# Layer 1 of a packed four-layer graph network: edge sum in one pass over high and low halves, row one-hots from a distance, leaky relu and residual on GpSimd

## The chip, the cores and the metric

One core of a Trainium2 chip runs the whole program. The metric is device time in microseconds (us), the median over timed runs of the same kernel. Engine names in the rows: PE is TensorE's matmul, PEld its weight load, DVE is VectorE, ACT is ScalarE, POOL is GpSimd, SP is SyncE (SPq marks the DMAs that its queue issues).

## The reference, cut to what matters

64 graphs of 128 nodes with 128 features go through four layers, each followed by a residual and a layer norm. `adj` holds ones for edges (about one in sixteen, and the diagonal). The change lies in layer 1, an attention over edges with 8 heads of 16 features:

```
g_l = (h @ W_l.T).reshape(b, n, H, F)
g_r = (h @ W_r.T).reshape(b, n, H, F)
g_sum = g_r[:, :, None, :, :] + g_l[:, None, :, :, :]
e = einsum('bijhf,f->bijh', leaky_relu(g_sum, 0.2), w_attn)
e = where(mask == 0, -inf, e)
a = softmax(e, axis=2)
attn_res = einsum('bijh,bjhf->bihf', a, g_r)
out = leaky_relu(attn_res.reshape(b, n, H * F), 0.2)
x = layernorm(x + out)
```

## The kernel before, in words

Layer 1 doesn't work on 128 x 128 pairs but on the edges of a graph, packed into `ECAP` = 1280 columns (10 tiles of 128). For each graph three one-hot matrices of 128 x 1280 are made: SI (which row an edge belongs to), SJ (which column) and SIT (SI transposed, by tiles). They are written to DRAM for layer 2, and layer 1 reads SJ and SIT back from there 14 steps later.

All five engines run the same sequence of steps (`every_step`, L416), one graph a step, each engine with its own program in its own order, and semaphores between them. In step n:
- **PE** gathers the sums g_r + g_l of graph n for each edge (`gather`, three chunks of 512, 512 and 256 columns, L506 to L509); sums the weighted edge values of an older graph into its 128 rows (the edge sum, `O`, L771, ten plain f32 matmuls, each of them two passes in the trace); gathers g_r rows to the edges of graph m = n - LAG with LAG = 14 (`S`, L796, 30 matmuls into three banks); adds marks and scores (L756, L749); transposes and projects the next graph (L807, L823); numbers columns (L481) and transposes SI (L491). The second bank of `S` is the one that the edge sum used, so L794 waits for `os_ok`, the copy of the edge sum by ACT.
- **ACT** does the scaled copies of the leaky relu for three chunks (`slope`, L851), once in eight steps a copy of 1280 scores (`es`, L869), the copy `os` of the edge sum (L874), the attention columns of `wt` (L883), once in eight steps an Exp, then copies for the next graph, and the first half of a row one-hot (`start_rows`, L448, 1280 columns).
- **DVE** numbers rows (L436, L440), takes the max of the leaky relu (`bend`, L928, chunks 0 and 1), then in steps with n mod 8 from 0 to 5 one long operation of the softmax (L948 to L970), then weights the gathered rows (`wt`, L979, three operations), then a part of the end of four graphs (`finished`, `joined`, `centred`: L986 to L1003 and L514, L516), then the third `bend`, SJ (L476), the low halves of the projection (L467) and the row one-hot SI (L457).
- **POOL** splits g_r of graph n into three bf16 pieces (L716 to L724, five operations), and raises `piece_ok`. It does nothing else here.
- **SP** issues every DMA from one queue, in order. In its step N: adjacency of graph N in; SI of graph N-2 out; SJ of graph N-3 out (L683); a wait for `piece_ok` of graph N-3 (L684) and the pieces out (L685); SIT out (L687); then for m = N - LAG - 2 the loads SJl, grl and SITl (L697 to L699), behind a wait for the edge sum of two graphs earlier. PE needs SJl and grl of that m in its step N-2, at `S` (L786, L787). ACT waits for `piece_ok` of the graph before, ahead of L903.

Numbers 0 to 63 of n run through all of it; n from 64 on (the tail) has only the edge work of the last 14 graphs. Steps -1 to 13 have no edge sum and no `S`.

Of the kernel before, what the change touches and what calls it, by code (L numbers as in the profile page):

```python
# [11 lines left out]
P = 128  # L12
# [340 lines left out]
def prepare(nc, e):  # L353
# [3 lines left out]
    with c:  # L357
# [8 lines left out]
        with nc.Block() as block:  # L366
            @block.gpsimd
            def _(pool):
# [4 lines left out]
                                   base=0, pattern=[[1, P]], channel_multiplier=-1).then_inc(mask_ok, 1)  # L373

# [7 lines left out]
            def _(v):  # L382
# [3 lines left out]
                q.add(v.tensor_scalar(e.unfirst[:, :], bank[:, 0:B], -1.0, None, ALU.mult))  # L386
# [3 lines left out]
                q.add(v.tensor_tensor(e.end[:, :], e.first[:, :], e.deg[:, :], ALU.add))  # L390
# [3 lines left out]
                q.add(v.tensor_tensor(e.general[:, :], worst[:, 0:1], worst[:, 1:2], ALU.max))  # L394
                q.wait()
# [133 lines left out]
def layer1_packed(nc, e):  # L529
# [6 lines left out]
    with c:  # L536
# [15 lines left out]
        s.after = sb("after", [P, ECAP], BF16)  # L552
# [6 lines left out]
        SITl = sb("SITl", [P, 2, TILES, P])  # L559
# [15 lines left out]
        wt = sb("wt", [P, 2, TILES, W])  # L575
        os = sb("os", [P, 2, Q, W])
# [54 lines left out]
        def summed(n, inner):  # L631
            return inner or LAG < n <= B + LAG
# [28 lines left out]
        with nc.Block() as block:  # L661
            @block.sync
            def _(sp):
                def step(K, pos, inner):
# [41 lines left out]
            def _(pool):  # L706
# [20 lines left out]
            def _(pe):  # L727
# [6 lines left out]
                def step(K, pos, inner):  # L734
                    n = 8 * K + pos
                    g, m, o = n + 1, n - LAG, n - LAG - 1
                    mb, ob = (pos - LAG) % 2, (pos - LAG - 1) % 2
# [26 lines left out]
                    if O:  # L764
                        pe.wait_ge(w_ok, 3 * o + 3)
                        pe.wait_ge(wa_ok, o + 1)
# [3 lines left out]
                        for j in range(TILES):  # L770
                            d = pe.matmul(ring[1][:, 0:W], SITl[:, ob, j, :], wt[:, ob, j, :],  # L771
# [61 lines left out]
                every_step(pe, step, LAG + 6)  # L833

            @block.scalar
            def _(act):
# [3 lines left out]
                def step(K, pos, inner):  # L840
                    n = 8 * K + pos
                    g, m, o = n + 1, n - LAG, n - LAG - 1
# [22 lines left out]
                    if soft(n, 0):  # L865
# [1289 lines left out]
```

## Time and profile before

| | before |
|---|---|
| median of 3 runs (lowest to highest) | 1443.3 us (1441.15 to 1445.49) |
| span of the profiled execution | 1440.6 us |
| PE busy | 1335.4 us, 93% of the span |
| DVE busy | 1150.7 us, 80% |
| ACT busy | 923.1 us, 64% |
| POOL busy | 321.7 us, 22% |
| mean DMA rate | 258 GB/s |

The trace holds one execution, and its span is 2.7 us under the median of the timed runs. Layer 1 runs from 128 us to 890 us of the span. Busy time counts an engine as busy while any of its instructions runs; a row of the timeline merges neighbouring instructions of one line and gives start, length, engine, line, operation and their count, and in brackets the idle time before it and what ended that.

### The profile page before, as it was taken

To read this page: it belongs to the slowest core of one execution; us is meant where nothing else is said; L and a number is where in the kernel's file an instruction comes from. 1 tells how busy PE (TensorE), PEld (TensorE's weight loads), DVE (VectorE), ACT (ScalarE), POOL (GpSimd) and SP (SyncE) were. 2 spreads that over 40 slices of the span, in tenths; PEclk is the share of its full clock that TensorE was granted. 3 is DMA by queue.
4 is the path that set the end of the run, shared out by engine and by line. 5 is a ranking of instruction groups with operands and counts; after the bars stand their busy time and mean duration, and the time that the engine had idled before them with its cause. 6 is when DMAs were issued, how large, how long until landed. Compare 5 with 4: busy or idle time off the path is not lost. (4 is left out here: it accounts for less than half of the span.)

```text
span 1440.6 us, 29223 instructions
## 1 busy us (share of the span) xinstructions
PE 1335.4 (93%) x9775; PEld 1117.2 (78%) x9834; DVE 1150.7 (80%) x2223; ACT 923.1 (64%) x2474; POOL 321.7 (22%) x579
## 2 busy tenths in 40 slices
PE   7984999999999999999999975999999999999867
PEld 6873666888888888888888874888888888888766
DVE  5875788787888878788787644698989898999967
ACT  5763666555555555555655212788888888888745
POOL 2012443233222232222322000000100010001176
PEclk9997999999999999999999998999999999999979
DMA  5302768988888888888888774987888788877244
GB/s 148 90 23 87 275 259 308 340 315 304 322 323 313 322 299 325 320 311 322 299 325 317 263 256 168 364 285 268 272 276 275 269 273 276 277 267 269 88 118 118
DMA packets 137592, 371.92 MB, mean 258 GB/s; under 512 B 12896, under 2 KB 71904, under 8 KB 137440
## 3 DMA queue, kind: packets, MB, share of 16 engines
q1 hardware_dynamic: 137440, 370.00, 72.6%
q8 instruction: 82, 1.34, 0.4%
q14 instruction: 70, 0.57, 0.1%
HBM read 233.64 MB, written 136.31 MB: 257 GB/s over the span
## 5 line engine op out<-in xcount | busy, mean ns | idle before, releaser
L1159 PE MATMUL wide<-W2c,c_h 128*128 128x128 f32 x1280 | 174.4, 275 | 3.1 <-issue 0.2
L749 PE MATMUL wide<-b_vv,put_w 128*128 128x512 f32 (+1 forms) x384 | 170.4, 525 | 4.2 <-DVE b_vv L928 4.0
L1159 PEld LDWEIGHTS wide<-W2c,c_h 128*128 128x128 f32 x1280 | 170.9, 194 | 3.4
L771 PE MATMUL bank<-b_wt,b_SITl 128*128 128x136 f32 x1280 | 160.1, 280 | 11.3 <-DVE b_wt L979 11.3
L771 PEld LDWEIGHTS bank<-b_wt,b_SITl 128*128 128x128 f32 x1280 | 156.4, 190 | 17.8 <-DVE b_wt L979 13.7
L979 DVE TENSOR_TENSOR b_wt<-bank,b_aT 128x512 f32<-128x512 f32 (+1 forms) x192 | 103.7, 596 | 77.7 <-PE bank L796 77.4
L928 DVE TENSOR_TENSOR b_vv<-duo,b_vv 128x512 f32<-128x512 f32 (+1 forms) x192 | 109.4, 597 | 55.1 <-ACT b_vv L851 54.3
L1289 DVE TENSOR_REDUCE c_var<-c_ysq 128x4 f32<-128x512 f32 (+1 forms) x192 | 113.4, 591 | 46.7 <-ACT c_ysq L1218 46.6
L1130 POOL TENSOR_SCALAR c_bb<-bet,deg 128x128 f32<-128x128 f32 x64 | 50.5, 806 | 416.9 <-DVE c_res L1349 416.9
L851 ACT ACTIVATE b_vv<-duo 128x512 f32<-128x512 f32 (+1 forms) x192 | 101.1, 526 | 48.2 <-PE duo L509 48.1
L1211 ACT ACTIVATE c_h<-bank,b1c 128x512 f32<-128x512 f32 (+1 forms) x192 | 118.8, 619 | 14.2 <-PE bank L1149 11.0
L1299 DVE TENSOR_TENSOR c_z<-wide,c_var 128x512 f32<-128x512 f32 (+1 forms) x192 | 115.7, 602 | 6.6
L796 PE MATMUL bank<-b_grl,b_SJl 128*128 128x128 bf16 x1920 | 117.6, 219 | 3.0 <-issue 1.4
L716 POOL CAST b_grp<-b_grs 128x128 bf16<-128x128 f32 x64 | 18.8, 293 | 450.0 <-ACT b_grs L903 450.0
L796 PEld LDWEIGHTS bank<-b_grl,b_SJl 128*128 128x128 bf16 x1920 | 112.1, 98 | 8.7 <-issue 6.1
L1306 DVE TENSOR_TENSOR c_zz<-c_z,c_zz 128x512 fp32r<-128x512 f32 (+1 forms) x192 | 113.7, 593 | 0.0
L1218 ACT ACTIVATE c_ysq<-wide 128x512 f32<-128x512 f32 (+1 forms) x192 | 99.0, 515 | 20.4 <-PE wide L1159 19.1
L718 POOL TENSOR_TENSOR b_grest<-b_grs,b_grp 128x128 f32<-128x128 f32 x64 | 110.6, 1727 | 5.2
L874 ACT COPY b_os<-bank 128x136 f32<-128x136 f32 x64 | 17.4, 272 | 141.1 <-PE bank L771 141.1
L476 DVE TENSOR_TENSOR b_SJ<-bank,number 128x512 fp32r<-128x512 f32 (+1 forms) x192 | 103.0, 592 | 0.2 <-PE bank L481 0.2
L1229 ACT CAST c_zz<-c_z 128x512 fp32r<-128x512 f32 (+1 forms) x192 | 102.8, 536 | 0.4 <-DVE c_z L1299 0.2
L891 ACT COPY b_xT<-duo 128x128 f32<-128x128 f32 x64 | 17.0, 266 | 134.2 <-PE duo L807 134.2
(227 smaller groups left out, 3309.9 us busy)
## 6 DMA issues: line engine op xcount, KB each, us to landing
si_d<-b_SI SPq DMA_DIRECT2D x64, 640.0 KB, 3.0
sj_d<-b_SJ SPq DMA_DIRECT2D x64, 640.0 KB, 4.1
sit_d<-b_SIT SPq DMA_DIRECT2D x64, 640.0 KB, 5.3
b_SJl<-sj_d SPq DMA_DIRECT2D x64, 640.0 KB, 5.8
b_SITl<-sit_d SPq DMA_DIRECT2D x64, 640.0 KB, 6.0
c_SJ<-sj_d SPq DMA_DIRECT2D x64, 640.0 KB, 5.1
c_SI<-si_d SPq DMA_DIRECT2D x64, 640.0 KB, 6.5
c_SIT<-sit_d SPq DMA_DIRECT2D x64, 640.0 KB, 4.0
```

The source lines that it names most:

```text
L476: v.tensor_tensor(s.SJ[:, pos % s.slots, chunk(k)], ring[k][:, 0:width(k)], e.number1[:, chunk(k)], ALU.is_equal).then_inc(s.sj_ok, 1)
L718: q.add(pool.tensor_tensor(grest[:, 0, :], grs[:, b, :], grp3[:, b, 0, :], ALU.subtract))
L749: pe.matmul(out, e.put_w[:, pos, :], vv[:, (pos + k) % 2, 0:width(k)], start=False, stop=(pos == R - 1)).then_inc(e_mm, 1)
L771: d = pe.matmul(ring[1][:, 0:W], SITl[:, ob, j, :], wt[:, ob, j, :], start=(j == 0), stop=(j == TILES - 1))
L796: d = pe.matmul(ring[k][:, P * (j - 4 * k):P * (j - 4 * k) + P], upper(SJl[:, mb, P * j:P * j + P]), grl[:, mb, c, :], start=(c == 0), sto ...
L928: v.tensor_tensor(vv[:, b, 0:w], bU[b][:, 0:w], vv[:, b, 0:w], ALU.max).then_inc(v_ok, 1)
L979: v.tensor_tensor(wt[:, mb, 4 * k:4 * k + rr, 0:P].rearrange("p r (h f) -> p r h f", h=HEADS), ring[k][:, 0:P * rr].rearrange("p (r h f) - ...
L1159: d = pe.matmul(bY[k][:, a:a + P], h[:, k, a:a + P], e.W2c[:, :], start=False, stop=(j == last))
L1211: act.activation(h[:, k, 0:width(k)], pair_bank(pos, k)[:, 0:width(k)], ACT.Relu, bias=e.b1c[:, 0:1]).then_inc(h_ok, 1)
L1289: v.tensor_reduce(var[:, k, 0:r], ysq[:, k, 0:width(k)].rearrange("p (j f) -> p j f", f=P), AX.X, ALU.add).then_inc(sum_ok, 1)
L1299: v.tensor_tensor(z[:, b, 4 * k:4 * k + r, :], bY[k][:, 0:width(k)].rearrange("p (j f) -> p j f", f=P), var[:, k, 0:r].unsqueeze(2).broadc ...
L1306: v.tensor_tensor(zz[:, b, js, P:2 * P], z[:, b, js, :], zz[:, b, js, 0:P].bitcast(F32), ALU.subtract).then_inc(zl_ok, 1)
```

## The change

- **Edge sum.** `wt` becomes single buffered. In the step after it is made, ACT copies it whole (10 tiles x 136 columns) into the high half of `wh`, rounded to F32R, and DVE writes the rest (wt minus high) into the low half. The edge sum runs one step later, as ten F32R matmuls of 272 columns (high and low side by side) on an F32R SITl. ACT copies 272 columns to `os`.
- **End of four graphs.** POOL adds the halves of `os` into `tot` (4 x 136 columns); DVE takes the reciprocal and the product as before; POOL then does the leaky relu (two tensor_scalars and an add) and the residual (an add), on 4 x 128 columns; DVE centres as before. POOL's new work stands ahead of its pieces of graph n, in steps with n mod 4 = 3 (`tot`) and 0 (the rest).
- **Row one-hots.** ACT takes the absolute distance of a column's number to the middle of a row's range in place of a Relu; DVE compares it with half the length by one tensor_scalar in place of a scalar_tensor_tensor.
- **Loads.** SITl has a place of its own, one SP step later; SJl and grl wait for `S` of two graphs earlier (g_mm) in place of the edge sum.
- In `prepare`, POOL clears 29 semaphores of layer 0, and the first and half-length columns are formed by other small operations.

The diff, cut to its core:

```diff
+                for spent in e.spent:
+                    pool.sem_clear(spent)
...
-    act.activation(s.after[:, :], e.number1[:, :], ACT.Relu, bias=e.unfirst[:, bass.ds(n, 1)]).then_inc(s.after_ok, 1)
+    act.activation(s.away[:, :], e.number1[:, :], ACT.Abs, bias=e.unmid[:, bass.ds(n, 1)]).then_inc(s.after_ok, 1)
...
-    v.scalar_tensor_tensor(s.SI[:, pos % 4, :], e.number1[:, :], e.end[:, bass.ds(n, 1)], s.after[:, :],
-                           ALU.is_le, ALU.min).then_inc(s.si_ok, 1)
+    v.tensor_scalar(s.SI[:, pos % 4, :], s.away[:, :], e.half[:, bass.ds(n, 1)], None, ALU.is_le).then_inc(s.si_ok, 1)
...
-        wt = sb("wt", [P, 2, TILES, W])
-        os = sb("os", [P, 2, Q, W])
+        wt = sb("wt", [P, TILES, W])
+        wh = sb("wh", [P, 2, TILES, 2, W], F32R)
+        os = sb("os", [P, 2, Q, 2, W])
+        tot = sb("tot", [P, Q, W])
+        bent = sb("bent", [P, Q, P])
...
-            return inner or LAG < n <= B + LAG
+            return inner or LAG + 2 <= n <= B + LAG + 1
...
-                            sp.wait_ge(o_mm, m - 1)
+                            sp.wait_ge(g_mm, 3 * m - 3)
                         sp.wait_ge(sj_out[b], r)
                         sp.wait_ge(gr_out[b], r)
-                        sp.wait_ge(sit_out[b], r)
                         sp.dma_start(SJl[:, b, :], e.sj_v[:, m, :]).then_inc(sj_in[b], 16)
                         sp.dma_start(grl[:, b, :, :], e.gr_v[:, m, :].rearrange("p (c f) -> p c f", f=P)).then_inc(gr_in[b], 16)
-                        sp.dma_start(SITl[:, b, :, :], e.sit_v[:, m, :].rearrange("p (j i) -> p j i", i=P)).then_inc(sit_in[b], 16)
-
-                every_step(sp, step, LAG + 2)
+                    m = n - LAG - 3
+                    b, r = m % 2, 16 * (m // 2 + 1)
+                    if inner or 0 <= m < B:
+                        if inner or m >= 2:
+                            sp.wait_ge(o_mm, m - 1)
+                        sp.wait_ge(sit_out[b], r)
+                        sp.dma_start(SITl[:, b, :, :].bitcast(F32),
+                                     e.sit_v[:, m, :].rearrange("p (j i) -> p j i", i=P)).then_inc(sit_in[b], 16)
+
+                every_step(sp, step, LAG + 3)
...
-                for n in range(B):
+                z = Steps(pool, seq_o)
+                for n in range(B + LAG + 3):
                     b = n % 2
+                    i = (n - LAG - 5) // Q
+                    if n >= LAG + 5 and n % Q == (LAG + 5) % Q and i < B // Q:
+                        pool.wait_ge(os_ok, Q * i + Q)
+                        if i > 0:
+                            pool.wait_ge(res_ok, i)
+                        pool.tensor_tensor(tot[:, :, :], os[:, i % 2, :, 0, :], os[:, i % 2, :, 1, :], ALU.add).then_inc(tot_ok, 1)
+                    i = (n - LAG - 6) // Q
+                    if n >= LAG + 6 and n % Q == (LAG + 6) % Q and i < B // Q:
+                        pool.wait_ge(res_ok, i + 1)
+                        z.add(pool.tensor_scalar(bent[:, :, :], s.res[:, :, :], 0.0, SLOPE, ALU.min, ALU.mult))
+                        z.add(pool.tensor_scalar(s.res[:, :, :], s.res[:, :, :], 0.0, 1.0, ALU.max, ALU.mult))
+                        z.wait()
+                        z.add(pool.tensor_tensor(s.res[:, :, :], s.res[:, :, :], bent[:, :, :], ALU.add))
+                        z.wait()
+                        pool.tensor_tensor(s.res[:, :, :], s.res[:, :, :], e.cur[:, Q * i:Q * i + Q, :], ALU.add).then_inc(own_ok, 1)
+                    if n >= B:
+                        continue
                     pool.wait_ge(s.hi_ok, 2 * n + 2)
...
-                        pe.wait_ge(w_ok, 3 * o + 3)
-                        pe.wait_ge(wa_ok, o + 1)
+                        pe.wait_ge(wl_ok, o + 1)
+                        pe.wait_ge(w_ok, 3 * min(m, B))
+                        if o > 0:
+                            pe.wait_ge(os_ok, o)
                         pe.wait_ge(sit_in[ob], 16 * (o // 2 + 1))
                         if A:
                             pe.wait_ge(s.sit_ok, 3 * n + 1)
                         for j in range(TILES):
-                            d = pe.matmul(ring[1][:, 0:W], SITl[:, ob, j, :], wt[:, ob, j, :],
+                            d = pe.matmul(ring[1][:, 0:2 * W], SITl[:, ob, j, :], wh[:, ob, j, :, :],
                                           start=(j == 0), stop=(j == TILES - 1))
                         d.then_inc(o_mm, 1)
...
+                    if weighted(n - 1, inner):
+                        act.wait_ge(w_ok, 3 * m)
+                        act.wait_ge(wa_ok, m)
+                        if inner or m >= 3:
+                            act.wait_ge(o_mm, m - 2)
+                        act.copy(wh[:, 1 - mb, :, 0, :], wt[:, :, :]).then_inc(wh_ok, 1)
                     if O:
                         act.wait_ge(o_mm, o + 1)
                         if o % Q == 0 and o >= 2 * Q:
-                            act.wait_ge(s.cen_ok, o // Q - 1)
-                        act.copy(os[:, (o // Q) % 2, o % Q, :], ring[1][:, 0:W]).then_inc(os_ok, 1)
+                            act.wait_ge(tot_ok, o // Q - 1)
+                        act.copy(os[:, (o // Q) % 2, o % Q, :, :],
+                                 ring[1][:, 0:2 * W].rearrange("p (a f) -> p a f", f=W)).then_inc(os_ok, 1)
...
-                            act.wait_ge(o_mm, m - 1)
-                        act.copy(wt[:, mb, :, P:W], aT[:, :, HEADS * r:HEADS * (r + 1)]).then_inc(wa_ok, 1)
+                        if inner or m >= 1:
+                            act.wait_ge(wl_ok, m)
+                        act.copy(wt[:, :, P:W], aT[:, :, HEADS * r:HEADS * (r + 1)]).then_inc(wa_ok, 1)
...
+                    if weighted(n - 1, inner):
+                        v.wait_ge(wh_ok, m)
+                        v.tensor_tensor(wh[:, 1 - mb, :, 1, :], wt[:, :, :], wh[:, 1 - mb, :, 0, :].bitcast(F32),
+                                        ALU.subtract).then_inc(wl_ok, 1)
...
-                            v.wait_ge(o_mm, m - 1)
+                        if inner or m >= 1:
+                            v.wait_ge(wl_ok, m)
...
-                        part = os[:, fours(n) % 2, :, :]
-                        f = Steps(v, seq_c, 5 * fours(n))
-                        v.wait_ge(os_ok, n - LAG - 1)
-                        f.add(v.reciprocal(rden[:, :, :], part[:, :, P:W]))
+                        f = Steps(v, seq_c, 2 * fours(n))
+                        v.wait_ge(tot_ok, fours(n) + 1)
+                        f.add(v.reciprocal(rden[:, :, :], tot[:, :, P:W]))
                         f.wait()
-                        f.add(v.tensor_tensor(s.res[:, :, :].rearrange("p q (h f) -> p q h f", h=HEADS),
-                                              part[:, :, 0:P].rearrange("p q (h f) -> p q h f", h=HEADS),
-                                              rden[:, :, :].unsqueeze(3).broadcast_to([P, Q, HEADS, HF]), ALU.mult))
-                        f.wait()
-                        f.add(v.scalar_tensor_tensor(s.res[:, :, :], s.res[:, :, :], SLOPE, s.res[:, :, :], ALU.mult, ALU.max))
-                    if joined(n):
-                        f = Steps(v, seq_c, 5 * fours(n))
-                        f.n = 3
-                        f.wait()
-                        own = e.cur[:, Q * fours(n):Q * fours(n) + Q, :]
-                        f.add(v.tensor_tensor(s.res[:, :, :], s.res[:, :, :], own, ALU.add))
+                        v.tensor_tensor(s.res[:, :, :].rearrange("p q (h f) -> p q h f", h=HEADS),
+                                        tot[:, :, 0:P].rearrange("p q (h f) -> p q h f", h=HEADS),
+                                        rden[:, :, :].unsqueeze(3).broadcast_to([P, Q, HEADS, HF]), ALU.mult).then_inc(res_ok, 1)
                     if centred(n):
-                        f = Steps(v, seq_c, 5 * fours(n))
-                        f.n = 4
-                        f.wait()
+                        f = Steps(v, seq_c, 2 * fours(n))
+                        f.n = 1
+                        v.wait_ge(own_ok, fours(n) + 1)
                         centre(v, e, s, f, fours(n))
```

## Rows read from the trace of the kernel before

**Rows 1.** Windows: stretch, length, busy PE PEld DVE ACT POOL, granted clock, DMA share, GB/s.

```profile
400.00:500.00 100.00, 100.00 (x788) 81.25 (x787) 85.00 (x137) 55.65 (x135) 28.56 (x45) 1.00 0.86 316
```

**Rows 2.** Timeline of POOL: first piece of three graphs in a row.

```profile
412.88 0.29 POOL L716 CAST b_grp<-b_grs 128x128 bf16<-128x128 f32 x1 [7.68 <-ACT b_grs L903]
...
424.02 0.29 POOL L716 CAST b_grp<-b_grs 128x128 bf16<-128x128 f32 x1 [7.68 <-ACT b_grs L903]
...
436.10 0.29 POOL L716 CAST b_grp<-b_grs 128x128 bf16<-128x128 f32 x1 [8.62 <-ACT b_grs L903]
```

**Rows 3.** Timeline of one steady step (n mod 8 = 5), all engines.

```profile
503.34 1.77 POOL L718 TENSOR_TENSOR b_grest<-b_grs,b_grp 128x128 f32<-128x128 f32 x1
...
503.42 0.50 PE L506 MATMUL duo<-b_SJ,b_hi 128*128 128x512 f32 x1
...
504.91 0.39 PE L508 MATMUL duo<-b_SI,b_hi 128*128 128x512 f32 x1
...
505.14 0.39 PE L509 MATMUL duo<-b_SI,b_lo 128*128 128x512 f32 x1
...
505.37 2.48 PE L771 MATMUL bank<-b_wt,b_SITl 128*128 128x136 f32 x20
...
505.57 0.60 ACT L851 ACTIVATE b_vv<-duo 128x512 f32<-128x512 f32 x1 [0.32 <-PE duo L509]
...
506.14 0.29 POOL L724 CAST b_grp<-b_grest 128x128 bf16<-128x128 f32 x1
506.45 0.46 SPq L685 DMA_DIRECT2D gr_d<-b_grp  x1
506.91 1.47 DVE L970 TENSOR_TENSOR b_top<-b_es,b_top 64x1280 f32<-64x1280 f32 x1
...
507.68 1.84 PE L796 MATMUL bank<-b_grl,b_SJl 128*128 128x128 bf16 x30
507.88 0.27 ACT L874 COPY b_os<-bank 128x136 f32<-128x136 f32 x1 [1.72 <-PE bank L771]
...
508.33 0.46 SPq L697 DMA_DIRECT2D b_SJl<-sj_d  x1
...
509.00 1.62 DVE L979 TENSOR_TENSOR b_wt<-bank,b_aT 128x512 f32<-128x512 f32 x3 [0.62 <-PE bank L796]
...
512.05 0.42 DVE L928 TENSOR_TENSOR b_vv<-duo,b_vv 128x256 f32<-128x256 f32 x1
```

**Rows 4.** Groups of instructions by line, whole span: ACT and DVE.

```profile
L457 DVE SCALAR_TENSOR_TENSOR b_SI<-number,end,b_after 128x1280 fp32r<-128x1280 f32 x64 | 98.9, 1545 | 0.0
...
L448 ACT ACTIVATE b_after<-number,unfirst 128x1280 bf16<-128x1280 f32 x64 | 86.6, 1353 | 2.2 <-DVE b_SI L457 2.2
...
L988 DVE TENSOR_TENSOR b_res<-b_os,b_rden 128x512 f32<-128x512 f32 x16 | 11.1, 692 | 0.5
...
L334 DVE TENSOR_SCALAR a_drop<-ain 128x512 bf16<-128x512 f32 x16 | 6.7, 418 | 2.8 <-PEq L2019 2.8
```

**Rows 5.** Groups of POOL by line and form, whole span.

```profile
L1770 POOL TENSOR_SCALAR d_dga<-ident,d_inv 128x128 f32<-128x128 f32 x64 | 23.5, 388 | 16.4 <-DVE d_inv L1848 16.4
...
L191 POOL TENSOR_TENSOR a_bp<-a_bp,a_bh 128x128 f32<-128x128 f32 x2 | 0.9, 426 | 0.2
...
L202 POOL CAST b3x<-a_pick 3x512 bf16<-3x512 f32 x1 | 0.6, 600 | 0.1
...
L169 POOL TENSOR_SCALAR a_mk<-a_mk 128x1 f32<-128x1 f32 x1 | 0.2, 191 | 0.1
```

**Rows 6.** L697 (SJl loads), issue to landing: 400 to 600, then the tail, 800 to 880.

```profile
DMA to landing us min/median/max: 5.5/5.8/7.0
...
DMA to landing us min/median/max: 3.9/4.6/5.9
```

**Rows 7.** Windows around a long idle time of PE, same columns as rows 1.

```profile
112.00:118.00 6.00, 0.00 (x0) 0.00 (x0) 2.41 (x4) 0.63 (x1) 4.65 (x14) 0.81 0.00 1
...
134.00:136.00 2.00, 2.00 (x13) 1.17 (x12) 1.56 (x5) 1.17 (x4) 0.48 (x2) 0.50 0.59 197
```

More of the change, by code:

```diff
@@ L89, in sb @@
             return c.enter_context(nc.sbuf_tensor("a_" + name, shape, dt))
+        e.spent = []
         def sem(name):
-            return c.enter_context(nc.semaphore("a_" + name))
+            e.spent.append(c.enter_context(nc.semaphore("a_" + name)))
+            return e.spent[-1]
         cur, ident = e.cur, e.ident
@@ L385, in _ @@
                 q.add(v.tensor_copy(e.first[:, :], bank[:, 0:B]))
-                q.add(v.tensor_scalar(e.unfirst[:, :], bank[:, 0:B], -1.0, None, ALU.mult))
+                q.add(v.tensor_scalar(e.unmid[:, :], e.deg[:, :], -0.5, -0.5, ALU.mult, ALU.add))
                 q.add(v.tensor_reduce(worst[:, 0:1], bank[:, P:P + B], AX.X, ALU.max))
@@ L389, in _ @@
                 q.wait()
-                q.add(v.tensor_tensor(e.end[:, :], e.first[:, :], e.deg[:, :], ALU.add))
+                q.add(v.tensor_scalar(e.half[:, :], e.deg[:, :], 0.5, -0.25, ALU.mult, ALU.add))
                 q.add(v.tensor_scalar(worst[:, 0:1], worst[:, 0:1], float(ECAP), None, ALU.is_gt))
@@ L394, in _ @@
                 q.add(v.tensor_tensor(e.general[:, :], worst[:, 0:1], worst[:, 1:2], ALU.max))
+                q.add(v.tensor_tensor(e.unmid[:, :], e.unmid[:, :], e.first[:, :], ALU.subtract))
                 q.wait()
@@ L551, in layer1_packed @@
         s.C = sb("C", [P, 2, P], F32R)
-        s.after = sb("after", [P, ECAP], BF16)
+        s.away = sb("away", [P, ECAP], BF16)
         s.SI = sb("SI", [P, 4, ECAP], F32R)
@@ L558, in layer1_packed @@
         SJl = sb("SJl", [P, 2, ECAP])
-        SITl = sb("SITl", [P, 2, TILES, P])
+        SITl = sb("SITl", [P, 2, TILES, P], F32R)
         s.xT = sb("xT", [P, P])
@@ L617, in layer1_packed @@
         wa_ok = sem("wa_ok")
+        wh_ok = sem("wh_ok")
+        wl_ok = sem("wl_ok")
         o_mm = sem("o_mm")
         os_ok = sem("os_ok")
+        tot_ok = sem("tot_ok")
+        res_ok = sem("res_ok")
+        own_ok = sem("own_ok")
+        seq_o = sem("seq_o")
         seq_c = sem("seq_c")
@@ L638, in finished @@
         def finished(n):
-            return n % Q == 3 and LAG + 5 <= n <= B + LAG + 1
-        def joined(n):
-            return n % Q == 0 and n >= LAG + 6
+            return n % Q == 0 and LAG + 6 <= n <= B + LAG + 2
         def centred(n):
-            return n % Q == 1 and n >= LAG + 7
+            return n % Q == 2 and n >= LAG + 8
         def spread(n):
-            return n % Q == 3 and n >= LAG + 9
+            return n % Q == 0 and n >= LAG + 10
         def fours(n):
-            return (n - LAG - 5) // Q
+            return (n - LAG - 6) // Q
         def eights(m):
@@ L831, in step @@
                         transpose_rows(pe, e, s, ring[0], pos + 1, 2)
-                every_step(pe, step, LAG + 6)
+                every_step(pe, step, LAG + 7)
             @block.scalar
@@ L910, in step @@
                             evacuate_rows(act, s, ring[(k + 1) % 3], K, pos + 1, k)
-                every_step(act, step, LAG + 6)
+                every_step(act, step, LAG + 7)
             @block.vector
@@ L978, in step @@
                             att = aT[:, 4 * k:4 * k + rr, HEADS * r:HEADS * (r + 1)]
-                            v.tensor_tensor(wt[:, mb, 4 * k:4 * k + rr, 0:P].rearrange("p r (h f) -> p r h f", h=HEADS),
+                            v.tensor_tensor(wt[:, 4 * k:4 * k + rr, 0:P].rearrange("p r (h f) -> p r h f", h=HEADS),
                                             ring[k][:, 0:P * rr].rearrange("p (r h f) -> p r h f", r=rr, h=HEADS),
@@ L1015, in step @@
                         select_rows(v, e, s, K, pos + 2, inner or n + 2 >= 4)
-                every_step(v, step, LAG + 6)
+                every_step(v, step, LAG + 7)
 def layer2_packed(nc, e):
@@ L1988, in adjacency_stack @@
         first = sb("first", [P, B])
-        unfirst = sb("unfirst", [P, B])
-        end = sb("end", [P, B])
+        unmid = sb("unmid", [P, B])
+        half = sb("half", [P, B])
         general = sb("general", [P, 1], I32)
@@ L2087, in adjacency_stack @@
         e.first = first
-        e.unfirst = unfirst
+        e.unmid = unmid
         e.identb = identb
-        e.end = end
+        e.half = half
         e.general = general
```

8 lines of the change are left out of this document (3 added, 5 removed).

## The prediction, made before the changed kernel was run

> **What bounds the kernel now.** I read the windows first: in the steady steps of layer 1 PE is busy all the time and DVE 85% of it, POOL 29% [rows 1]. The next view is POOL's timeline, as a clock of the steps: 11.14 us from one graph to the next, and 12.08 in the one of eight in which PE transposes exponentials, so 90.06 for eight [rows 2]. Then the timeline of one step [rows 3]. Times with a plus count from its start, the gather at 503.42. PE runs the edge sum from +1.95, `S` from +4.26, and the next step starts at +11.14, which is 6.88 after `S` starts. The reader should also see what is not busy but in order: SP sends graph n's pieces at +3.03, the moment POOL's last piece ends (+3.01), issues the load of SJl at +4.91, and that load takes 5.8 to land [rows 6], at +10.7. The `S` that needs it is at +15.4, in the next step. So the loads have 4.7 us to spare, and POOL's pieces stand ahead of them in SP's queue.
>
> **PE's saving.** The edge sum is 20 passes in 2.48, or 0.124 each [rows 3]. An F32R pass of 512 columns starts 0.23 after the one before (504.91, 505.14) [rows 3]; 272 columns at that rate are 0.122, and ten of them 1.24. Ends: 1.24 (the old pace of a pass) and 2.3 (ten passes of 512). I take 1.24, since 272 lies nearer to the narrow pass. It frees 1.24 a step.
>
> **What ACT gives back.** `S` could now start at +3.0 and want its second bank at +3.7 (12 of the 30 matmuls of 1.84). That bank is freed by the copy `os`, and ahead of `os` on ACT stands the new copy to `wh`. ACT ends `slope` of chunk 1 at +2.75 [rows 3]. 1360 columns at L448's 1.353 per 1280 [rows 4] are 1.44, so +4.2; `os`, 272 columns, lies between 0.27 (136) and 0.60 (512) [rows 3], say 0.39: +4.6. PE waits 0.9 in `S`, and a plain step is 11.14 - 1.24 + 0.9 = 10.8. When n mod 8 is 0 the copy of 1280 scores comes before both, another 1.35.
>
> **What DVE gets.** The one-hot falls from 1.545 to about 0.85 (L334's tensor_scalar of 512 columns takes 0.418 where L988's two-tensor form takes 0.692 [rows 4]; ends 0.7 and 1.545). But the bends behind it wait for ACT's `slope` until +2.75, and after them DVE now waits for `wh` until +4.2, so the 0.7 ends in a wait. Then the low half: 1360 columns at L970's 1.47 per 1280 [rows 3] is 1.56, to +5.8; the softmax operation 1.47, to +7.2; `wt` 1.62, to +8.8, where before it ended at +7.2. From the third bend to the next step 2.51 pass (512.05 to 514.56) [rows 2, 3], so the six steps of eight with a softmax operation become 11.26. Of the end of four graphs DVE keeps reciprocal and product, 1.04 (0.69 [rows 4], and half of it), and mean and centring, 1.38, both behind `wt`; removed are two operations of 0.69 in four steps. By n mod 8 from 0: 13.7, 11.26, 12.64, 11.26, 12.3, 11.26, 11.74, 10.8. Together 95.0, so 4.9 over before, with all loads in time. PE's gain is used up by one chain, ACT `wh`, DVE low, softmax operation, `wt`, third bend.
>
> **What POOL does to the loads.** This is the largest term. In step n mod 4 = 0 POOL waits for DVE's product of that same step before it starts that graph's pieces. The product ends at +9.9 (n mod 8 = 4) or +11.3 (0). POOL's four operations on 512 columns: a tensor_tensor took 0.426 at 128 columns, a tensor_scalar 0.388, and one column 0.191 [rows 5], so 1.13 and 0.98 at 512. With 0.2 for waits the four take 4.4 (ends 2.6, four times the cast of 512 columns [rows 5] and the waits; 6.7, four times the 128-column times and the waits). The pieces, unhindered, take 2.1 (three casts of 0.29, two subtractions of 0.43, gaps). POOL is also held: L718, the same subtraction as L191's 0.426, took 1.77 here, as it began with DVE's one-hot [rows 3, 5]. DVE's one-hot, numbering and low half stand in the way for 0 to 3.3; I take 1.5. Pieces are done at +17.9 or +19.3. SP then sends pieces and SIT, and issues SJl 1.9 later [rows 3]; landing is 5.8 with a full queue and 4.6 with less in it [rows 6]. The queue is empty by then: 4.6. SJl lands at +24.4 or +25.8, 12.1 into the next step, where `S` is wanted at +3.0. That step becomes 12.1 + 6.88 = 19.0 in place of 11.26, twice in eight steps: 95.0 + 15.4 = 110.4 against 90.06, so +20.3 per eight. Steps 20 to 63 are 5.5 eights: **+112 us**. In steps n mod 4 = 3 POOL waits for `os` (+4.6) and adds 544 columns (1.2, up to 2.6 later behind low half and softmax), so those loads land about 1.7 late, and DVE's chain to +8.8 hides that.
>
> The Trainium skill, GPSIMD Engine Reference, Engine selection, speaks against this move: a two-input elementwise operation belongs on VectorE, GpSimd being about half as fast. By that and L988's 0.69 an add would take 1.4, which makes the four operations 0.5 longer and the sum some 6 us larger; the sum above goes by the POOL rows.
>
> **The clock.** PE idles some 9 us in each of the 11 stalled steps. Where it idled for 6 us the granted clock fell to a mean of 0.81, and with PE busy again it stood at 0.50, the 1.2 GHz level, for two whole us [rows 7]. I take 1.8 lost for each stall (ends 0 and 2.5): **+20**.
>
> **The rest.** Steps 16 to 19: +2. First steps, with no edge work: the shorter one-hot is worth 0 to 0.7 a step, taken -4. Tail: `wt`, `wh` and low form one chain of 4.8 a step, with a softmax operation in six, against 5.1 before (edge sum 2.48, first bank about 1, `wt` 1.62); at the very end POOL's 5.6 replaces DVE's; taken +4 (-6 to +12). Clearing 29 semaphores: 0 to 5.5 (0.191 each [rows 5]), partly beside DVE's small operations, taken +1. The Abs replaces a Relu over the same columns: nothing, with the low half as cover in any case.
>
> Sum: 112 + 20 + 2 - 4 + 4 + 1 = +135. On the profiled span of 1440.6 that is 1575.6; the runs' median lies 2.7 over the span, so **1578**. With the chain behind the product 5 shorter or 6 longer, the case runs from about 1510 to 1640.
>
> **Rivals.**
> - *Loads in time* (0.11). If POOL's pieces came early enough, only the 4.9 per eight stays: 27 + 3, about 1473. Against it: POOL's program is in order, and SP's wait on the pieces stands ahead of SJl. It needs the load 8 us earlier than worked out, more than POOL's whole end work (4.4) and its hindrance (1.5).
> - *PE's saving comes through* (0.12, faster). Same place, but `os` and the low half also find cover, so that PE alone sets the step: 1.24 less in 49 steps (61) and about 12 in the tail, 1443 - 73 = 1370. For it: PE is the engine at 100% [rows 1], and ACT has room (56%). Against it: the copies stand in order ahead of a bank that PE wants. It decides where `os` ends by +3.7 and SJl lands by +3.0.
> - *Nothing moves* (0.03): saving and waits cancel within 0.3%, 4.3 us, about the least that a measurement of this kernel can tell from no change.
>
> **How the numbers follow.** The main case has 0.74. With the first rival that makes slower 0.85, faster 0.12, same 0.03. The range reaches down to the first rival (1465) and up to 1635: left out are 0.15 for the other two rivals and about 0.05 above.
>
> **What would show it.** In the changed trace: `S` (L796's successor) released by the SJl load in steps n mod 4 = 1, with PE idle for 7 to 10 us and a granted clock under 1.00; POOL's pieces in n mod 4 = 0 only after four new operations of about 1 us; the edge sum in 1.2 to 1.3; within `S` a wait of about 0.9 for the ACT copy in the other steps; DVE's low half at 1.56 and one-hot at 0.85. PE without idle time in the steady steps would prove the forecast wrong, and so would pieces that finish in the first half of every step.

## The result, and the profile after

The changed kernel takes 1621.2 us (median of 4 runs), 1.1237 times the kernel before [1.1213, 1.1262]; its profiled execution has a span of 1619.3 and a mean granted clock of 0.927. The forecast was 1578 in a range from 1465 to 1635.

Where the time went, from the starts of DVE's low half of a graph's projections (L472, one for each graph). From graph 0 to 63 pass 830.6 us (134.9 to 965.5) where 661.1 passed before: +169.5. The start is 0.5 shorter. Behind graph 63 lie 653.8 in place of 644.1: the tail of layer 1 is 13 longer, layers 2 and 3 are 4 shorter. Together +178.7, the difference of the spans. Eight steps, by n mod 8 from 0, are 13.11, **24.89**, 12.12, 12.44, 11.78, **25.07**, 11.79 and 10.51, so 121.7 where [rows 2] gave 90.06.

Windows of the changed kernel (columns as in [rows 1]), first a stretch that [rows 1] also shows, then the idle part of one stalled step and what follows it:

```profile
400.00:500.00 100.00, 80.94 (x565) 60.91 (x562) 71.36 (x110) 54.96 (x118) 26.67 (x36) 0.91 0.71 257
...
450.00:458.00 8.00, 0.00 (x0) 0.00 (x0) 0.81 (x1) 1.27 (x1) 3.78 (x9) 0.57 0.60 193
...
460.00:462.00 2.00, 2.00 (x22) 2.00 (x20) 1.07 (x2) 0.00 (x0) 0.00 (x0) 0.50 0.99 391
...
464.00:466.00 2.00, 2.00 (x10) 1.28 (x9) 0.00 (x0) 0.63 (x3) 0.00 (x0) 0.80 1.01 412
```

PE, busy in all of [rows 1], is idle for a fifth. In the stalled step it does nothing for 12 us, the granted clock falls to the 1.2 GHz level, and it is still there while PE works again. The timeline of that step (n mod 8 = 5, from 443.49 to 468.57), POOL, SP and PE:

```profile
441.33 1.92 POOL L740 TENSOR_SCALAR b_bent<-b_res 128x512 f32<-128x512 f32 x1 [12.13 <-DVE b_res L1035]
443.23 1.93 POOL L741 TENSOR_SCALAR b_res<-b_res 128x512 f32<-128x512 f32 x1
445.24 1.30 POOL L743 TENSOR_TENSOR b_res<-b_res,b_bent 128x512 f32<-128x512 f32 x1
446.62 1.27 POOL L745 TENSOR_TENSOR b_res<-b_res,cur 128x512 f32<-128x512 f32 x1
447.83 1.64 POOL L751 CAST b_grp<-b_grs 128x128 bf16<-128x128 f32 x1
449.55 1.55 POOL L753 TENSOR_TENSOR b_grest<-b_grs,b_grp 128x128 f32<-128x128 f32 x1
...
452.02 0.29 POOL L759 CAST b_grp<-b_grest 128x128 bf16<-128x128 f32 x1
...
452.34 0.32 SPq L696 DMA_DIRECT2D gr_d<-b_grp  x1
...
453.25 0.37 SPq L707 DMA_DIRECT2D b_SJl<-sj_d  x1
453.66 0.93 SPq L708 DMA_DIRECT2D b_grl<-gr_d  x1
...
458.87 3.36 PE L833 MATMUL bank<-b_grl,b_SJl 128*128 128x128 bf16 x30 [11.99 <-DMA b_grl<-gr_d]
...
468.57 0.50 PE L511 MATMUL duo<-b_SJ,b_hi 128*128 128x512 f32 x1
```

It reads from top to bottom as one chain: DVE's product ends at 441.24, POOL's four operations end at 447.9, the pieces at 452.3, SP sends them and issues the loads, grl lands after 5.0 (SJl, issued 0.4 ahead of it, had landed 0.2 earlier), and only then can `S` start, at half its pace (3.36 where [rows 3] has 1.84). SP's waits between 400 and 600 say the same, where before the longest wait for the pieces (then L685 for L724) was 0.7:

```profile
SPq L696 <- POOL b_grp L759: 83.0, 10, 19.0
```

The page's costliest group was foretold as to place and cause; L1169, an operation of a later layer that the change leaves alone, is needed further on; the low half and the copy to `wh` stand there too:

```profile
L833 PE MATMUL bank<-b_grl,b_SJl 128*128 128x128 bf16 x1920 | 141.4, 238 | 160.9 <-DMA b_grl<-gr_d 149.3
...
L1169 POOL TENSOR_SCALAR c_bb<-bet,deg 128x128 f32<-128x128 f32 x64 | 50.6, 808 | 413.2 <-DVE c_res L1388 413.2
...
L991 DVE TENSOR_TENSOR b_wh<-b_wt,b_wh 128x1360 fp32r<-128x1360 f32 x64 | 104.0, 1625 | 47.8 <-ACT b_wh L912 47.6
...
L912 ACT CAST b_wh<-b_wt 128x1360 fp32r<-128x1360 f32 x64 | 84.7, 1324 | 22.8 <-DVE b_wt L1027 22.8
```

PE's waits for grl come to 149 us; the span is 178.7 longer.

### The profile page after: what moved, and what is told of

Its sections match the earlier page's. It is cut to its first block and busy times, and to the rows that moved or that the text cites. A ratio compares the mean times of both kernels' runs of the same rounds, so it can differ in the third digit from the quotient of the medians.

```text
span 1619.3 us, 28244 instructions
## 1 busy us (share of the span) xinstructions
PE 1321.7 (82%) x9135; PEld 1075.6 (66%) x9194; DVE 1203.8 (74%) x2256; ACT 1012.0 (62%) x2538; POOL 428.9 (26%) x659
## 5 line engine op out<-in xcount | busy, mean ns | idle before, releaser
L833 PE MATMUL bank<-b_grl,b_SJl 128*128 128x128 bf16 x1920 | 141.4, 238 | 160.9 <-DMA b_grl<-gr_d 149.3
L833 PEld LDWEIGHTS bank<-b_grl,b_SJl 128*128 128x128 bf16 x1920 | 127.3, 108 | 175.2 <-issue 158.6
L784 PE MATMUL wide<-b_vv,put_w 128*128 128x512 f32 (+1 forms) x384 | 175.7, 540 | 0.1
L972 DVE TENSOR_TENSOR b_vv<-duo,b_vv 128x512 f32<-128x512 f32 (+1 forms) x192 | 115.3, 601 | 80.6 <-ACT b_vv L888 80.0
L1169 POOL TENSOR_SCALAR c_bb<-bet,deg 128x128 f32<-128x128 f32 x64 | 50.6, 808 | 413.2 <-DVE c_res L1388 413.2
L991 DVE TENSOR_TENSOR b_wh<-b_wt,b_wh 128x1360 fp32r<-128x1360 f32 x64 | 104.0, 1625 | 47.8 <-ACT b_wh L912 47.6
L808 PE MATMUL bank<-b_wh,b_SITl 128*128 128x272 f32 x640 | 96.0, 298 | 24.1 <-issue 21.7
L808 PEld LDWEIGHTS bank<-b_wh,b_SITl 128*128 128x128 f32 x640 | 90.6, 195 | 30.5 <-issue 25.3
L751 POOL CAST b_grp<-b_grs 128x128 bf16<-128x128 f32 x64 | 40.9, 639 | 257.5 <-ACT b_grs L947 257.5
L912 ACT CAST b_wh<-b_wt 128x1360 fp32r<-128x1360 f32 x64 | 84.7, 1324 | 22.8 <-DVE b_wt L1027 22.8
```

Of the source, the lines that this page charges most:

```text
L784: pe.matmul(out, e.put_w[:, pos, :], vv[:, (pos + k) % 2, 0:width(k)], start=False, stop=(pos == R - 1)).then_inc(e_mm, 1)
L808: d = pe.matmul(ring[1][:, 0:2 * W], SITl[:, ob, j, :], wh[:, ob, j, :, :], start=(j == 0), stop=(j == TILES - 1))
L833: d = pe.matmul(ring[k][:, P * (j - 4 * k):P * (j - 4 * k) + P], upper(SJl[:, mb, P * j:P * j + P]), grl[:, mb, c, :], start=(c == 0), sto ...
L972: v.tensor_tensor(vv[:, b, 0:w], bU[b][:, 0:w], vv[:, b, 0:w], ALU.max).then_inc(v_ok, 1)
L991: v.tensor_tensor(wh[:, 1 - mb, :, 1, :], wt[:, :, :], wh[:, 1 - mb, :, 0, :].bitcast(F32), ALU.subtract).then_inc(wl_ok, 1)
```

## The experiments

All ratios are against the kernel before, run on the same chip.

**1. pieces_first.** In POOL's program, graph n's pieces stand ahead of the end of four graphs.

```diff
-                    if n >= B:
-                        continue
-                    pool.wait_ge(s.hi_ok, 2 * n + 2)
...
                 for n in range(B + LAG + 3):
                     b = n % 2
+                    if n < B:
+                        pool.wait_ge(s.hi_ok, 2 * n + 2)
...
                     i = (n - LAG - 5) // Q
```

> The changed kernel, but in each of POOL's iterations the pieces of graph n come first and the new work (tot, or leaky relu and residual) behind them. No operation is added or removed. Theory (POOL's new work is late for one reason, it stands ahead of the pieces, and SP's queue waits for them ahead of the loads): the stalled steps (n mod 8 = 1 and 5) fall from 25 us to 11 to 12, 11 of them by some 13.5 each, and the time from 1621 to about 1470, still 25 to 30 above the kernel before, from the chain of the copy to wh, the low half and the softmax operation. Rival (the new work costs by its own length on POOL and by the port that it shares with DVE, wherever it stands): no more than 30 us fall, over 1590.

1478.0, ratio 1.0261 [1.0238, 1.0285]. The order alone was worth 143 us. The steps with n mod 8 = 1 and 5 are now 11.65 and 11.66, eight steps 95.1 to 95.6. The same work, in another order in POOL's program, leaves one wait of PE for grl between 400 and 500, of 2.3.

**2. loads_first.** POOL's program as changed; on SP the loads of SJl and grl stand at the head of a step instead, ahead of the wait for the pieces.

```diff
+                    m = n - LAG - 2
...
+                        sp.dma_start(SJl[:, b, :], e.sj_v[:, m, :]).then_inc(sj_in[b], 16)
...
                     m, b = n - 2, pos % 2
...
                         sp.wait_ge(piece_ok, n - 2)
...
-                        sp.dma_start(SJl[:, b, :], e.sj_v[:, m, :]).then_inc(sj_in[b], 16)
...
                     m = n - LAG - 3
```

> The changed kernel, but in each of SP's steps the loads of SJl and grl stand ahead of the wait for the pieces and of the stores, in place of behind them; POOL as in the changed kernel. Theory (the queue's order carries POOL's lateness to PE): POOL's pieces are as late as before the edit, but the loads of the stalled steps are out earlier; those steps fall to 11 to 12 us, and the steps behind them (n mod 8 = 2 and 6) may lose 1 to 2; about 1475 to 1495. Rival (PE waits for the pieces themselves, or for POOL by another way): over 1590.

1514.3, ratio 1.0494 [1.0475, 1.0513]: the stall of `S` is gone, which confirms that the load's place behind the pieces carried it, but the time is 19 to 39 over the expectation: the steps with n mod 8 = 2 and 6 lose 1.5 to 6, not 1 to 2. The waits between 400 and 600 name what is late there, two loads that the edit left where they were, the adjacency behind the wait for the pieces in the step before, SITl behind that of its own step:

```profile
DVE b_number L442 <- DMA b_ain<-in_adj_dram: 14.6, 5, 5.0
...
PE bank L808 <- DMA b_SITl<-sit_d: 8.5, 4, 3.6
```

**3. end_on_dve.** pieces_first, with `tot`, leaky relu and residual of four graphs back on DVE (the relu as one scalar_tensor_tensor).

```diff
-                        pool.tensor_tensor(tot[:, :, :], os[:, i % 2, :, 0, :], os[:, i % 2, :, 1, :], ALU.add).then_inc(tot_ok, 1)
...
-                        z.add(pool.tensor_scalar(bent[:, :, :], s.res[:, :, :], 0.0, SLOPE, ALU.min, ALU.mult))
...
+                        v.tensor_tensor(tot[:, :, :], part[:, :, 0, :], part[:, :, 1, :], ALU.add).then_inc(tot_ok, 1)
...
+                        f.add(v.scalar_tensor_tensor(s.res[:, :, :], s.res[:, :, :], SLOPE, s.res[:, :, :], ALU.mult, ALU.max))
```

> The changed kernel with the end of four graphs back on DVE, the sum of the halves too (one operation of 544 columns in n mod 4 = 0, leaky relu and residual in n mod 4 = 1); POOL has only its pieces. Theory: no load is late, steps without a stall as in the changed kernel, DVE's chain longer by 0.75 in n mod 4 = 0 and by 1.4 in n mod 4 = 1; about 1490 to 1505, over pieces first by some 25. Rival (the stall comes from the edge sum in halves, with the copy, the low half or the moved load of SITl): stays over 1590.

1476.6, ratio 1.0235 [1.0213, 1.0257], which is pieces_first's time. Eight steps are 96.2, about 1 longer, so some 5 over the stage; behind graph 63 lie 647.5 in place of 653.8. I had charged DVE 12 to 27 for the work and left out two things that POOL's operations cost: their length at the very end, and a hindrance of DVE in the steps with n mod 8 = 3, which fall from 12.45 to 11.29. There POOL's `tot` lies beside a scan of the softmax. In pieces_first:

```profile
398.03 1.57 DVE L990 TENSOR_TENSOR b_wh<-b_wt,b_wh 128x1360 fp32r<-128x1360 f32 x1 [0.52 <-ACT b_wh L911]
398.36 2.45 POOL L749 TENSOR_TENSOR b_tot<-b_os 128x544 f32<-128x544 f32 x1 [1.98 <-ACT b_os L916]
399.53 2.64 DVE L981 TENSOR_TENSOR_SCAN b_top<-b_mark,b_top 64x640 f32<-64x640 f32 x1
```

and the same scan in end_on_dve, with nothing of this on POOL:

```profile
401.11 1.48 DVE L967 TENSOR_TENSOR_SCAN b_top<-b_mark,b_top 64x640 f32<-64x640 f32 x1
```

So in this order of the steps the move to POOL buys nothing even where it stalls nothing.

**4. onehot_only.** The kernel before with the new row one-hots alone (Abs on ACT, one tensor_scalar on DVE).

```diff
-    act.activation(s.after[:, :], e.number1[:, :], ACT.Relu, bias=e.unfirst[:, bass.ds(n, 1)])
+    act.activation(s.away[:, :], e.number1[:, :], ACT.Abs, bias=e.unmid[:, bass.ds(n, 1)])
...
+    v.tensor_scalar(s.SI[:, pos % 4, :], s.away[:, :], e.half[:, bass.ds(n, 1)], None, ALU.is_le).then_inc(s.si_ok, 1)
```

> The kernel before with one part of the change, the row one-hots (Abs of the distance, one tensor_scalar compare, the small operations in the preparation). Theory: DVE's one-hot falls from 1.55 to 1.2 or less, but in the steady steps PE sets the time, so only steps -1 to 13 gain, 0.33 each: 4 to 5 us, ratio 0.997. Rival (DVE at 85% sets the steady steps in part): 0.3 us or more in each of 64 steps, 15 to 25 us, ratio 0.985 to 0.99.

1436.9, ratio 0.9965 [0.9953, 0.9977]. Steady steps stay at 11.14. Eleven of the first 14 steps, where DVE's work is in the chain, fall from 7.70 to 7.36: 0.34 x 11 = 3.7 of the 5.1 gained.

**5. os_first.** pieces_first, with the copy `os` ahead of the copy to `wh` on ACT, so that `S` gets its second bank early.

```diff
+                    if O:
+                        act.wait_ge(o_mm, o + 1)
...
                     if weighted(n - 1, inner):
...
-                    if O:
-                        act.wait_ge(o_mm, o + 1)
```

> The kernel pieces_first (1478), with ACT's copy os of the edge sum ahead of its copy to wh. Theory (in steps with a softmax operation DVE's chain, copy to wh, low half, softmax operation, wt, third bend, sets the time, not the bank that PE waits for): PE's wait for os in S falls from 0.9 to 0.1 or less, but the copy to wh ends 0.9 later (the edge sum must end first), and the six softmax steps of eight become 0.5 to 0.9 longer; 1495 to 1515. Rival (PE's wait for the bank of os is what costs): some 0.5 to 0.9 a step gained, 1435 to 1455.

1576.7, ratio 1.0922 [1.0897, 1.0948]: the sign as expected, the size not (62 over the upper end; 35 of it lies in the tail, 689.2 behind graph 63 in place of 653.8, which the expectation left out). `S` no longer waits, but the copy to `wh` now stands behind the edge sum, and the low half, softmax operation, `wt` and third bend behind it: the low half starts 5.0 into a step (493.69, the edge sum ending at 492.0), where it started 4.0 into the step shown above, and PE then waits for `wt`. The steps with a softmax operation are mostly 1 to 2.5 longer, and the granted clock is 0.91 in both windows from 400 to 600. What part the clock has was not separated.

```profile
DVE b_wh L990 <- ACT b_wh L917: 25.9, 16, 1.9
...
PE bank L486 <- DVE b_wt L1026: 20.3, 13, 1.9
```

**6. late_halves.** pieces_first, with `wt` in two buffers and both halves taken off the chain: ACT copies to `wh` after `os` and the attention columns, DVE takes the low half at the end of the step.

```diff
-        wt = sb("wt", [P, TILES, W])
+        wt = sb("wt", [P, 2, TILES, W])
...
-                        act.copy(wh[:, 1 - mb, :, 0, :], wt[:, :, :]).then_inc(wh_ok, 1)
                     if O:
...
                         act.copy(wt[:, mb, :, P:W], aT[:, :, HEADS * r:HEADS * (r + 1)]).then_inc(wa_ok, 1)
+                    if weighted(n - 1, inner):
...
+                        act.copy(wh[:, 1 - mb, :, 0, :], wt[:, 1 - mb, :, :]).then_inc(wh_ok, 1)
...
                         split_low(v, s, pair_bank(pos, 1), K, pos + 1, inner or g >= 1, 2)
+                    if weighted(n - 1, inner):
+                        v.wait_ge(wh_ok, m)
```

> The kernel pieces_first with wt in two buffers, the copy to wh behind os and the attention columns on ACT, and the low half behind split_low at the end of DVE's step, ahead of the row one-hot; so neither stands ahead of os or of the softmax operation with a wait. No operation is added. Theory: steps by n mod 8 become about 11.4, 10.3, 11.7, 10.3, 11.4, 10.3, 10.9, 9.9, together 86 against 90 before and 95 in pieces_first; 1415 to 1435, under the kernel before. Rival (DVE's load and the shared port are the limit wherever the halves stand): 1455 to 1480.

1470.8, ratio 1.0197 [1.0168, 1.0226], a miss of 36 or more, and inside the rival's range. Eight steps did fall, from 95 to 90.0, so the chain took a part of PE's saving; that they did not fall to 86 is in the main n mod 8 = 1 and 5, at 12.4 and not 10.3 (experiments 7, 8 and 10 look at DVE there). And behind graph 63 now lie 679 us (1467.4 less 788.0) where pieces_first had 654.

**7. late_old_onehot.** late_halves with the old one-hot: the diff of experiment 4, turned round.

```diff
-    v.tensor_scalar(s.SI[:, pos % 4, :], s.away[:, :], e.half[:, bass.ds(n, 1)], None, ALU.is_le).then_inc(s.si_ok, 1)
+    v.scalar_tensor_tensor(s.SI[:, pos % 4, :], e.number1[:, :], e.half[:, bass.ds(n, 1)], s.away[:, :],
+                           ALU.is_le, ALU.min).then_inc(s.si_ok, 1)
```

> The kernel late_halves with the row one-hots as in the kernel before (Relu and scalar_tensor_tensor). Theory (with the edge sum halved DVE sets the steady steps, so that its 0.4 on the one-hot counts there): 0.3 to 0.4 longer a step in some 40 steps and 5 in the first, 12 to 25 us over late_halves. Rival (only the first steps gain from it, as in the kernel before): 4 to 6 us.

1500.8, ratio 1.0397 [1.037, 1.0424], 30 more than late_halves and 5 over the expectation. Five of eight steps are 0.7 longer (n mod 8 = 0, 1, 2, 4, 5). Of the 33 between the profiled spans 21 lie in the steps from 16 on, 7 in the first steps, 4 behind graph 63. Once the chain is off the path DVE sets most steps, and the one-hot, worth 5 us in the kernel before, is worth 30.

**8. late_max.** late_halves with POOL's leaky relu in two operations (one tensor_scalar, one add).

```diff
-                        z.add(pool.tensor_scalar(bent[:, :, :], s.res[:, :, :], 0.0, SLOPE, ALU.min, ALU.mult))
-                        z.add(pool.tensor_scalar(s.res[:, :, :], s.res[:, :, :], 0.0, 1.0, ALU.max, ALU.mult))
+                        z.add(pool.tensor_scalar(bent[:, :, :], s.res[:, :, :], 0.0, SLOPE - 1.0, ALU.min, ALU.mult))
```

> The kernel late_halves with the leaky relu on POOL in two operations in place of three (0.8 of the negative part taken off: one tensor_scalar, one add). Theory (with the pieces first POOL's end work is off the path): within 4 us of late_halves, a few us better in the tail at most. Rival (POOL's length or its hold on the shared port is on the path): 10 us or more.

1466.5, ratio 1.0163 [1.0141, 1.0185]. Only steps 1 and 5 change, from 12.4 to 12.0: POOL's work is not on the path by its length, it holds up DVE, as this timeline of both in such a step shows. POOL's two adds lie beside DVE; the one-hot takes 0.9 and the numbering scan 0.5 where POOL is quiet.

```profile
448.86 2.74 POOL L755 TENSOR_TENSOR b_res<-b_res,b_bent 128x512 f32<-128x512 f32 x1
...
450.37 1.92 DVE L463 TENSOR_SCALAR b_SI<-b_away,half 128x1280 fp32r<-128x1280 bf16 x1
451.68 1.75 POOL L757 TENSOR_TENSOR b_res<-b_res,cur 128x512 f32<-128x512 f32 x1
452.21 1.50 DVE L442 TENSOR_TENSOR_SCAN b_number<-ones,first,b_ain 128x128 f32<-128x128 f32 x1
```

In the tail, where no new graph comes, the late order puts everything in series. Two steps of late_max there:

```profile
823.61 1.62 DVE L1021 TENSOR_TENSOR b_wt<-bank,b_aT 128x512 f32<-128x512 f32 x3 [0.95 <-PE bank L831]
826.13 1.57 DVE L1047 TENSOR_TENSOR b_wh<-b_wt,b_wh 128x1360 fp32r<-128x1360 f32 x1
...
827.75 2.63 PE L806 MATMUL bank<-b_wh,b_SITl 128*128 128x272 f32 x10 [3.28 <-DVE b_wh L1047]
830.19 2.25 PE L831 MATMUL bank<-b_grl,b_SJl 128*128 128x128 bf16 x30
...
831.58 1.62 DVE L1021 TENSOR_TENSOR b_wt<-bank,b_aT 128x512 f32<-128x512 f32 x3 [2.07 <-PE bank L831]
```

`wt`, low half, edge sum (at half pace) and `S` follow each other, 7.97 from `wt` to `wt`.

**9. late_tail.** late_max, with the early order in the last steps only: the copy to `wh` ahead of `os`, the low half ahead of `wt`.

```diff
+                    if weighted(n - 1, inner) and not inner and n >= B:
+                        v.wait_ge(wh_ok, m)
...
                     if S:
                         v.wait_ge(at_ok, 2 * eights(m))
...
-                    if weighted(n - 1, inner):
+                    if weighted(n - 1, inner) and (inner or n < B):
                         v.wait_ge(wh_ok, m)
```

ACT's copy has the same two conditions, ahead of `os` and behind `wa`.

> Late_max with the early order put back in the last steps only (those with no new graph): there ACT copies to wh ahead of os, and DVE takes the low half after the softmax operation and before wt, so that wh is copied beside the softmax operation. If late_max lost its 25 us of the tail to the series of wt, wh, low half, edge sum and S, a tail step is now DVE's 1.47 + 1.56 + 1.62 = 4.65 and the whole comes to 1432 to 1446 (late_max 1466.5, less 25, and a little for the shorter step). Rival, that the tail is lost to something else (the lower clock, loads): 1456 or more.

1429.4, ratio 0.992 [0.9905, 0.9935], 37 under late_max and 3 below the expectation. Behind graph 63 lie 642.5. The same place in its tail, two steps 4.51 apart:

```profile
829.48 1.62 DVE L1031 TENSOR_TENSOR b_wt<-bank,b_aT 128x512 f32<-128x512 f32 x3 [0.88 <-PE bank L831]
832.50 1.58 DVE L1021 TENSOR_TENSOR b_wh<-b_wt,b_wh 128x1360 fp32r<-128x1360 f32 x1
833.99 1.61 DVE L1031 TENSOR_TENSOR b_wt<-bank,b_aT 128x512 f32<-128x512 f32 x3
```

The edge sum no longer stands between one `wt` and the next; PE takes it in 1.50, beside DVE. The granted clock is back as well, 0.78 in late_max and 1.00 here, and that is a part of the 37 (25 were expected for the series alone). The window 820 to 840 of late_max, then of late_tail:

```profile
820.00:840.00 20.00, 12.56 (x108) 11.63 (x109) 11.63 (x13) 8.33 (x20) 5.74 (x3) 0.78 0.66 211
```

```profile
820.00:840.00 20.00, 13.65 (x170) 12.63 (x170) 16.18 (x22) 11.13 (x23) 10.44 (x4) 1.00 0.85 285
```

**10. late_tail_dve.** late_tail with the end of four graphs on DVE, by the diff of experiment 3.

```diff
+                        v.tensor_tensor(tot[:, :, :], part[:, :, 0, :], part[:, :, 1, :], ALU.add).then_inc(tot_ok, 1)
```

> late_tail with the end of four graphs (sum, leaky relu, residual) back on DVE, POOL left with the pieces alone. In late_max the one-hot took 1.92 and the numbering scan 1.50 beside POOL's adds, where they take 0.9 and 0.5 alone. If that hindrance is what the move to POOL costs DVE, DVE's 2.1 to 2.4 of added work per four graphs is given back and the time is within 8 us of late_tail. Rival, that the work alone counts because DVE sets the step: 20 to 30 us above late_tail.

**1419.9, ratio 0.985 [0.9834, 0.9866]**: the fastest version, 21.6 under the kernel before and 9.5 under late_tail, a little more than the 8 that were allowed for. DVE does more work in less time. Two of its groups that POOL's adds held up, from 400 to 600, in late_max (late_tail has 1296 and 780):

```profile
L463 DVE TENSOR_SCALAR b_SI<-b_away,half 128x1280 fp32r<-128x1280 bf16 x18 | 23.3, 1296 | 0.0
...
L442 DVE TENSOR_TENSOR_SCAN b_number<-ones,first,b_ain 128x128 f32<-128x128 f32 x18 | 14.1, 782 | 0.0
```

and in late_tail_dve:

```profile
L463 DVE TENSOR_SCALAR b_SI<-b_away,half 128x1280 fp32r<-128x1280 bf16 x18 | 18.2, 1013 | 0.0
...
L442 DVE TENSOR_TENSOR_SCAN b_number<-ones,first,b_ain 128x128 f32<-128x128 f32 x18 | 8.9, 496 | 0.0
```

They give back 0.28 + 0.29 a step, 2.3 in four steps, against some 2.1 of added work (three operations of 0.67 to 0.71). A third group, the scan that `tot` held up, falls from a mean of 1.86 to 1.50 over four in this stretch, some 0.6 in eight steps. Eight steps are 87.5 in place of 89.2; of these 1.7 the three groups less the added work explain about 1.0; the rest was not traced.

## Why the prediction came out as it did

- **The stall** was named in place and order, and experiments 1 and 2 show it from two sides: take the pieces, or the load, out from behind POOL's end work, and it is gone. The releaser was off by one load: grl, issued behind SJl and left out of my working, lands 0.2 after it and ends the wait.
- **Its size was not.** The stalled step was put at 19.0, with 1.8 more for the clock; it takes 24.8 on average (25.07 in the one shown). DVE's product came when it was expected (+9.5 in its step, taken +9.9). POOL's four operations, taken at 4.4, need 6.6: the adds 1.3 (taken 1.13), the tensor_scalars 1.92 (taken 0.98). That is the term that was mis-sized: the price went by a straight line from one column to 128 through [rows 5], and even four times L1770's 0.388 is 1.55. L1169 above (in the kernel before, the same operation is L1130, 806 ns) was a nearer row: a tensor_scalar of 128 columns at twice L1770's price, for a reason that the runs don't show. The pieces took 4.5 (taken 3.6). From their end to `S` pass 6.6 as taken (6.5), but by luck: the load of SJl is issued after 0.9 and not 1.9, it lands after 5.1 and not 4.6, and `S` starts 0.5 behind that landing. So `S` started 15.4 into its step and not 12.1. From there the next step is 9.7 away, not 6.88: the clock costs 2.8, not 1.8, over the upper end of 2.5 that I gave it. The rows bear this out: in the window from 464 a mean of 0.80 puts the rise to full clock at 464.8, so PE worked 5.9 us at half pace, and half of that is 3.0. Together 4.0 a stall on average, some 44 us over 11 stalls.
- **Where it idles, the clock falls**: shown, with the price above.
- **The chain that eats PE's saving.** The eight steps without stall were put at 95.0; pieces_first has 95.1 to 95.6. PE's saving itself was sized right: in pieces_first `S` starts 1.27 after the edge sum does (443.66, 444.93). The wait within `S` is a part of the same chain's price that came out smaller, 0.24 to 0.26 in plain steps, not 0.9. Single kinds were off, so that the sum is met is in part luck: n mod 8 = 3 takes 12.4, not 11.26, and that is POOL's hold on DVE (11.29 without it, experiment 3); 0 takes 13.1, not 13.7. The terms as written, +4.2, 1.56, 1.47, 1.62 and 2.51, add up to 11.36 and not 11.26, some 3 us over the stage. That the chain holds the step, and not PE or the copies as such, late_halves shows: off the chain, the halves cost 5 us less per eight.
- **The one-hot lost in a wait**: right for this kernel (experiment 4: nothing in steady steps, -0.34 in most of the first, -4 forecast), and conditional, as experiment 7 shows.
- **The tail** was put at +4, with 12 as its upper end, and is +13. From the last `wt` to the end of the last centring 18.3 us pass, 8.5 before; with the end of four graphs on DVE (end_on_dve) they are 12.5, so 5.8 of it is POOL's. And a softmax operation lengthens the chain, which was put at 4.8 a step: most steps with one take 5.9 (5.07 before), the others 4.7. The start and the first 16 steps gave -4.9. The sum over: +135, 44 for the stalls, 9 for the tail, -4 for the other six kinds of step and -4 in layers 2 and 3 make 180, of 178.7 measured.
- **Rivals.** *Loads in time* was put at 1473; pieces_first, which is that case made true, takes 1478.0. *PE's saving comes through* (1370) is not reached even by the best version, late_tail_dve: with chain and stall gone DVE has as much to do as PE (94.5 and 94.6 of 100 us, from 400).

The Trainium skill, GPSIMD Engine Reference, Engine selection, was weighed ahead of the run: a two-input elementwise operation on GpSimd at half VectorE's pace. The trace agrees, 1.27 for the add where DVE's took 0.69. The larger price lay elsewhere, in what the operations stood in front of.

## What to carry to other kernels

Work moved to an engine with room costs by its place in that engine's program: ask what stands behind it, which queue waits for that, and which load stands behind that in turn. A saving on the bound engine comes through only when the work that pays for it (here two halves of a copy) is put where no chain runs through it; that place differed here between the steady steps and the tail, and one order for both cost 37 us. And two engines side by side are not independent: taking adds off POOL made DVE's other instructions shorter, in the fastest version by more than the work that DVE took back.

## What the runs showed of the hardware

On POOL a tensor_scalar of two operations with one input is slower than an add with two inputs. At the end of layer 1 of the changed kernel, beside little other work:

```profile
1065.05 1.92 POOL L741 TENSOR_SCALAR b_res<-b_res 128x512 f32<-128x512 f32 x1
1067.06 1.26 POOL L743 TENSOR_TENSOR b_res<-b_res,b_bent 128x512 f32<-128x512 f32 x1
```

The Trainium skill, GPSIMD Engine Reference, Engine selection, has one-input operations there at roughly line rate; this two-operation form was not, and the measurement decides.

POOL and DVE hold each other up in both directions: [rows 3] showed a POOL subtraction at 1.77, experiment 3 a DVE scan at 2.64 for 1.48, experiment 8 a one-hot at 1.92 for 0.9 and a scan at 1.50 for 0.5. The rows of experiment 3 read as turns: DVE's low half ends at 399.60, `tot`, begun beside it, ends 1.2 later (it takes 1.36 in late_tail), and the scan, begun at 399.53, ends 1.4 after `tot`. The Trainium skill, GPSIMD Engine Reference, Specifications, has the two sharing their interfaces to SBUF, with contention when DVE reads two SBUF inputs or runs in a two-port mode; the rows agree for the low half, the scans and [rows 3]'s old one-hot, which have two inputs, and give the price; the new one-hot has one, and whether it runs in such a mode no run here shows.
